# Finer interleaving of the preparation stage: statistics and normalisation in thirds, the scale chain inside the pair in front, bias parts later

## What was changed

- VectorE's statistics of images 2, 3 and 4 are taken two strips at a time (six strips to an image), and one stage earlier: image 2's between the first six turns, image 3's and 4's after steps 1, 2 and 3 of pairs 0 and 1. Their end (`bn_aggr` and what follows) comes with the last third.
- ScalarE's normalisation of images 2, 3 and 4 is done two strips at a time, after steps 0, 2 and 4. The high part of the image is made after step 5 (before: 4), the low part after the whole pair (before: step 4).
- `tap_scale` is cut in two: the diagonals are made after step 4, TensorE's `bound` follows step 5 as before, and the rest runs on VectorE ahead of the low part of step 6 (before: all of it after step 5). For pair 0 it stands ahead of `x_low(1)`.
- The batch-norm scales are made inside pair 0 (before: behind it); the split of the bias and the copy of `w2T` go from the preparation into batch 0, and TensorE waits for them in batch 1.

```diff
-    LN_AT, NORM_AT, SCALE_AT = 0, 2, 5
-    XHI_AT, XLO_AT, LN_BACK_AT = 4, 4, 5
+    LN_PARTS, NORM_PARTS = {1: 0, 2: 1, 3: 2}, {0: 0, 2: 1, 4: 2}
+    XHI_AT, SPREAD_AT, BN_AT, LN_BACK_AT = 5, 4, 2, 5
...
+        def third(k):
+            return range(k * NT // 3, (k + 1) * NT // 3)
...
-            def normalise_x(n):
+            def normalise_x(n, strips=range(NT)):
                 act.wait_ge(rstd_step, 2 * (n + 1))
-                for t in range(NT):
+                for t in strips:
...
-                last.then_inc(xn_ready, 1)
+                if NT - 1 in strips:
+                    last.then_inc(xn_ready, 1)
...
-                    if j == NORM_AT and pair + 2 <= BI:
-                        normalise_x(pair + 2)
+                    if j in NORM_PARTS and pair + 2 <= BI:
+                        normalise_x(pair + 2, third(NORM_PARTS[j]))
                     if j == XHI_AT and pair + 2 <= BI:
                         x_high(pair + 2)
-                if pair == 1:
-                    act.wait_ge(w2_turned, 2)
-                    nc.scalar.copy(w2T[:, :], pL[:, 0:TAPS]).then_inc(w2_ready, 1)
...
+                    if b == 0 and k == 1:
+                        act.wait_ge(w2_turned, 2)
+                        nc.scalar.copy(w2T[:, :], pL[:, 0:TAPS]).then_inc(w2_ready, 1)
...
+            def ln_stats(n, strips):
+                s = Steps(dve, ln_step, n, LN_STEPS, strips[0])
+                dve.wait_ge(x_loaded[n % XBUFS], 16 * (n // XBUFS + 1))
+                for t in strips:
+                    s.did(nc.vector.bn_stats(st[:, n % 2, t, :], xa[:, n % XBUFS, t, :]))
+
-            def ln(n):
+            def ln(n, strips=range(NT)):
                 i = n % 2
...
+                ln_stats(n, strips)
+                s = Steps(dve, ln_step, n, LN_STEPS, NT)
                 s.settle()
...
-            def tap_scale(pair):
+            def spread_mags(pair):
                 if pair == 0:
                     dve.wait_ge(id_loaded, 16)
                 for a in range(2):
                     dve.wait_ge(mag_ready, 2 * pair + a + 1)
                     nc.vector.tensor_scalar(dg[:, a, :], ident[0:OG * KS, 0:OG * KS], mags[:, 2 * pair + a:2 * pair + a + 1], None,
                                             ALU.mult).then_inc(mags_spread, 1)
+
+            def tap_scale(pair):
...
             for j in range(V_TURNS):
                 v_low(j)
+                if j in (1, 3):
+                    ln_stats(2, third(j // 2))
+            spread_mags(0)
+            tap_scale(0)
             x_low(1)
-            tap_scale(0)
+            ln(2, third(2))
             for pair in range(PAIRS_OG):
                 for j in range(U_PAIR):
+                    if j == U_PAIR - 1 and pair + 1 < PAIRS_OG:
+                        tap_scale(pair + 1)
                     u_low(U_PAIR * pair + j)
                     if j < V_TURNS and pair + 1 < BI:
                         v_low(V_TURNS * (pair + 1) + j)
-                    if j == LN_AT and pair + 2 <= BI:
-                        ln(pair + 2)
-                    if j == XLO_AT and pair + 2 <= BI:
-                        x_low(pair + 2)
-                    if j == SCALE_AT and pair + 1 < PAIRS_OG:
-                        tap_scale(pair + 1)
-                if pair == 0:
-                    dve.wait_ge(par_loaded, 16 * 7)
...
-                if pair == 1:
-                    split_bias()
+                    if j in LN_PARTS and pair + 3 <= BI:
+                        if LN_PARTS[j] < 2:
+                            ln_stats(pair + 3, third(LN_PARTS[j]))
+                        else:
+                            ln(pair + 3, third(2))
+                    if j == SPREAD_AT and pair + 1 < PAIRS_OG:
+                        spread_mags(pair + 1)
+                    if pair == 0 and j == 0:
+                        dve.wait_ge(par_loaded, 16 * 7)
...
+                    if pair == 0 and j == BN_AT:
+                        bn_scales()
+                if pair + 2 <= BI:
+                    x_low(pair + 2)
...
+                    if b == 0 and k == 2:
+                        split_bias()
...
-                    if j == SCALE_AT and pair + 1 < PAIRS_OG:
+                    if j == U_PAIR - 2 and pair + 1 < PAIRS_OG:
                         bound(pair + 1)
...
-            pe.wait_ge(w2_ready, 1)
-            pe.wait_ge(bias_split, 7)
...
+                        if b == 1 and k + c == 0:
+                            pe.wait_ge(w2_ready, 1)
+                            pe.wait_ge(bias_split, 7)
```

More of the change, by code:

```diff
@@ L1058, in split_bias, with bn_scales @@
                         s.settle()
+            def bn_scales():
+                s = Steps(dve, bn_step, 0, BN_STEPS, 2)
+                dve.wait_ge(bn_rstd, 1)
+                s.did(tt(bnp[:, 7:8], bnp[:, 6:7], bnp[:, 1:2], ALU.mult))
+                s.settle()
+                s.did(nc.vector.tensor_scalar(w2s, w2s, bnp[:, 7:8], None, ALU.mult))
+                s.did(stt(bnp[:, 0:1], bnp[:, 0:1], bnp[:, 7:8], bnp[:, 2:3], ALU.mult, ALU.add))
+                s.settle()
+                s.did(nc.vector.tensor_scalar(w2T[0:TAPS, :], ident[0:TAPS, 0:TAPS], bnp[:, 0:1], None, ALU.mult))
+                s.at(BN_STEPS)
             ln(0)
@@ L1071, in _ @@
                         v_low(V_TURNS * (pair + 1) + j)
-                    if j == LN_AT and pair + 2 <= BI:
-                        ln(pair + 2)
-                    if j == XLO_AT and pair + 2 <= BI:
-                        x_low(pair + 2)
-                    if j == SCALE_AT and pair + 1 < PAIRS_OG:
-                        tap_scale(pair + 1)
-                if pair == 0:
-                    dve.wait_ge(par_loaded, 16 * 7)
[L1080 to L1090, removed]
-                if pair == 1:
-                    split_bias()
+                    if j in LN_PARTS and pair + 3 <= BI:
[7 more added lines that the diff above has]
+                        dve.wait_ge(par_loaded, 16 * 7)
+                        s = Steps(dve, bn_step, 0, BN_STEPS)
+                        s.did(nc.vector.tensor_scalar(bnp[:, 5:6], bnp[:, 4:5], 1e-5, None, ALU.add))
+                        s.did(tt(bnp[:, 0:1], bnp[:, 0:1], bnp[:, 3:4], ALU.subtract))
+                    if pair == 0 and j == BN_AT:
+                        bn_scales()
+                if pair + 2 <= BI:
+                    x_low(pair + 2)
             for b in range(B):
```

## The program it belongs to

```python
# x: (4, 256, 48, 48) f32
def _ln_c(v, eps=1e-6):                      # normalise over the 256 channels
    m = jnp.mean(v, axis=1, keepdims=True); s = jnp.var(v, axis=1, keepdims=True)
    return (v - m) / jnp.sqrt(s + eps)

def _L0_conv_ref(x, w1, b1, w2, b2, bn_gamma, bn_beta, bn_mean, bn_var):
    # _attn_kernel: 7x7 convolution, dilation 2, 256 -> 128 channels, + b1, relu;
    # 1x1 convolution 128 -> 49, + b2; batch norm with given statistics; relu; softmax over 49
    attn = _attn_kernel(x, w1, b1, w2, b2, bn_gamma, bn_beta, bn_mean, bn_var)
    xp = jnp.pad(x, ((0, 0), (0, 0), (PAD, PAD), (PAD, PAD)))
    out = jnp.zeros_like(x)
    for p in range(K * K):                   # 49 shifted sums, weighted by position
        ki, kj = divmod(p, K); oi, oj = (ki * DIL, kj * DIL)
        out = out + xp[:, :, oi:oi + H, oj:oj + W] * attn[:, p][:, None, :, :]
    return out

x = x + _L0_conv_ref(_ln_c(x), ...)
t = _to_tokens(x)                            # then a two-expert FFN and a layer norm
t = t + _L0_ffn_ref(_ln_t(t), ...)
```

## Where the time went without the edit

| what | value |
|---|---|
| median of 3 runs | 1072.17 us (1070.05 to 1075.75) |
| the profiled execution's own time | 1070.16 us |
| its span | 1068.4 us |
| TensorE matmul busy | 970.3 us (91%) |
| VectorE busy | 731.8 us (68%) |
| ScalarE busy | 541.4 us (51%) |
| GpSimd busy | 144.3 us (14%) |
| mean granted TensorE clock | 0.956 |

### One profiled run, no edit

One profiled execution on the slowest core, in us unless ns is written; L12 is line 12 of the kernel. 1 busy time (PEld: TensorE's weight loads), 2 busy tenths in 40 slices (PEclk: granted clock), 3 DMA queues, 4 the chain that ended last, 5 costly groups with the idle time before them and its releaser, 6 DMA issues. The chain is left out here.

```text
span 1068.4 us, 19438 instructions
## 1 busy us (share of the span) xinstructions
PE 970.3 (91%) x7649; PEld 749.9 (70%) x7649; DVE 731.8 (68%) x1826; ACT 541.4 (51%) x963; POOL 144.3 (14%) x163
## 2 busy tenths in 40 slices
PE   2675899999999999999999835999999999999997
PEld 1565666677677666667999833777787777777776
DVE  3656545648845953655766746689888987998776
ACT  5556243344443522234455325857667685676751
POOL 1000000000010002110112201011111121112211
PEclk9878899999999999999999866999999999999999
DMA  9411111101400201022555442052133214212101
GB/s 267 146 38 44 45 45 45 50 19 52 123 23 2 81 27 52 14 46 46 164 156 172 113 131 66 3 147 60 32 85 95 61 43 135 61 31 61 42 19 45
DMA packets 89692, 77.08 MB, mean 72 GB/s; under 512 B 24604, under 2 KB 86445, under 8 KB 89502
## 3 DMA queue, kind: packets, MB, share of 16 engines
q1 hardware_dynamic: 79680, 66.32, 22.3%
q10 hardware_dynamic: 9920, 9.51, 2.9%
HBM read 46.42 MB, written 29.40 MB: 71 GB/s over the span
## 5 line engine op out<-in xcount | busy, mean ns | idle before, releaser
L1213 PE MATMUL pM<-V,U 128*128 128x368 f16 (+3 forms) x2016 | 319.4, 314 | 0.0
L1213 PEld LDWEIGHTS pM<-V,U 128*128 128x128 f16 x2016 | 194.3, 97 | 100.6
L1702 ACT ACTIVATE gf<-pH,b1c,sc 128x384 f32<-128x384 f32 x192 | 127.9, 669 | 110.0 <-issue 89.8
L1896 DVE SCALAR_TENSOR_TENSOR gl<-gf,sc,gh 128x384 f16<-128x384 f32 x192 | 146.1, 792 | 43.6 <-ACT gh L1693 43.0
L2053 PE MATMUL pY<-w2h,gh 128*128 128x256 f16 x576 | 157.0, 273 | 0.0
L2053 PE MATMUL pY<-w2l,gh 128*128 128x256 f16 x576 | 157.0, 273 | 0.0
L2053 PE MATMUL pY<-w2h,gl 128*128 128x256 f16 x576 | 157.0, 273 | 0.0
L2037 PE MATMUL pH<-xh,w1h 128*128 128x384 f16 x384 | 127.0, 331 | 6.2 <-DVE w1l L1855 5.5
L2037 PE MATMUL pH<-xl,w1h 128*128 128x384 f16 x384 | 126.8, 330 | 0.0
L2037 PE MATMUL pH<-xh,w1l 128*128 128x384 f16 x384 | 126.8, 330 | 0.0
L696 ACT CAST V<-pV 128x384 f16<-128x384 f32 x96 | 45.5, 477 | 153.7 <-PE pV L1184 153.6
(11 more groups left out here) (260 smaller groups left out, 1490.5 us busy)
## 6 DMA issues: line engine op xcount, KB each, us to landing
xa<-in_xt SPq DMA_DIRECT2D x16, 576.0 KB, 6.2
xs_scratch<-xs SPq DMA_DIRECT2D x16, 576.0 KB, 4.3
tk<-t_scratch SPq DMA_DIRECT2D x24, 384.0 KB, 3.4
out<-o SPq DMA_DIRECT2D x24, 384.0 KB, 2.7
U<-xs_scratch SPq DMA_DIRECT2D x16, 480.0 KB, 4.5
w1r<-in_ew SPq DMA_DIRECT2D x8, 512.0 KB, 4.1
w2r<-in_ew SPq DMA_DIRECT2D x8, 512.0 KB, 6.2
V<-in_w1g SPq DMA_DIRECT2D x5, 784.0 KB, 14.6
```

What stands on the lines that cost most here:

```text
L1213: return nc.tensor.matmul(out[:, :, first:end], U[:, k, hi_u, piece, :], V[:, b % 2, hi_v, k, c, :, first + TILES * d:end + TILES * d], st ...
L1702: nc.scalar.activation(gf[:, (JB * m + j) % GBUFS, :], pH[:, (JB * m + j) % HBUFS, 0:CN], ACT.Gelu, bias=b1c[:, j // FB, j % FB:j % FB + 1 ...
L1896: stt(gl[:, sl, j, :], gf[:, (JB * m + j) % GBUFS, :], scale_of(b, G_UP), gh[:, sl, j, :], ALU.mult, ALU.subtract).then_inc(g_step, 1)
```

## Measured

The edit saved 2.5% of the run time.

| | before | after |
|---|---|---|
| median | 1071.45 us (1070.05 to 1075.75, 4 runs) | 1045.71 us (1043.49 to 1048.75, 4 runs) |
| profiled execution's own time | 1070.16 us | 1043.68 us |
| its span | 1068.4 us | 1041.9 us |
| first turn of batch 0 starts at | 127.28 us | 100.60 us |
| from there to the end of the span | 941.12 us | 941.30 us |

The ratio is 0.9749, with a 95% interval of 0.9717 to 0.978: 25.7 us by the medians, where 20 were forecast. The last two lines of the table say where it comes from: all of it (26.7 us) lies ahead of batch 0, and behind it nothing changed.

What follows compares the result with a forecast made beforehand. The prediction took order, not engine capacity, to bound the preparation: pair 0 minus 8, pairs 1 and 2 minus 11, pair 3 minus 1, start minus 2, 22 us in all; taking off 20 gave 1052 us, range 1045 to 1062.

Steps and rivals of the forecast that it cites:

- That the preparation's gain reaches the end: From batch 0's first turn, about 127.3 us, TensorE is almost always busy, so what the preparation gains should reach the end.
- That order and not any engine's capacity bounded the preparation: Preparation: no engine is full, one stands behind another's long work; TensorE's largest wait is 18.0 us for the diagonals.
- That the instructions are the same, and so busy time stays, with only their places moved: Preparation: instructions keep number and size, but for their splitting, so busy time stays and only places move.
- the 20 us at which pairs 1 and 2 were put: Pairs 1 and 2 go from 25 and 26 us to about 20, minus 11 together.
- The bound itself: VectorE's busy time of 17.43 us in pair 2, taken as the floor just under pairs 1 and 2.
- Pair 0 was put at 21 us: Pair 0, with its batch-norm wait, goes from some 29 us to 21, minus 8.
- Pair 3 gained 1.3 us (forecast 1): Pair 3 starts without a slow clock, minus 1 us.
- the start 2.1 (forecast 2): Start of the preparation: the low part of image 1 leaves the first scale's chain, minus 2 us.
- The 2 us kept back for new waits: Of 22 us summed, 20 are taken off, for waits appearing elsewhere, as for the next image's low part at pair's end.
- The scale chain: Preparation: most of the scale chain, with the image's low part, goes behind work TensorE has already been given.
- The way to slower that was named: Near 35 us, image 3's statistics and batch-norm parameters stall VectorE on late loads, plus new pair-end waits: 1078 us; slower 0.02.

## Looking back

### Why the direction was right and the size too small

The change took the kernel from 1071.45 to 1045.71 us (ratio 0.9749, 0.9717 to 0.978). The forecast was 1052, a gain of 20.

**The main cause** is the order of work on VectorE and ScalarE in front of what TensorE waits for in the preparation. Batch 0 now starts at 100.60 us in place of 127.28, and from there to the end the two kernels take 941.30 and 941.12 us. The largest part is the order at each pair's end, in front of TensorE's sum over the diagonals of the scale. With the next image's split alone put back to its old place ahead of the diagonals, batch 0 started 14.6 us later (some 3.5 of them from a later DMA in that execution); with the diagonals alone put back after step 5, 9.1 us; with both, and the old order at the start, 16.4. So either old piece brings back most of the loss. With statistics and normalisation in one piece again it started 7.7 us later, with the bias parts behind pairs 0 and 1 again 6.1. These do not add up exactly (16.4, 7.7 and 6.1 make 30.2, not 26.7), since each part put back lengthens waits and lowers the clock that the others share; how much of the overlap is the clock was not measured. Each start is read from one traced execution.

**That the preparation's gain reaches the end** held, to 0.2 us.

**That order and not any engine's capacity bounded the preparation** held: in pair 1 no engine's busy time reached 19 us of 25.45, and with the order changed the pair takes 18.21, with TensorE busy for 13.78, VectorE for 15.49 and ScalarE for 15.10.

**That the instructions are the same, and so busy time stays, with only their places moved** is the step that failed, and with it the 20 us at which pairs 1 and 2 were put, "a little above VectorE's 17.43". It held for VectorE (731.8 us over the whole span before, 731.0 after) and ScalarE (541.4 and 541.2), but not for TensorE: its busy time in the four pairs fell from 66.58 to 54.08 us. The forecast had read the granted clock of 0.70 in pair 1 and priced it only for pair 3, at 1 us. The clock follows the waits: in the kernel before it was 0.81, 0.70, 0.90 and 0.90 in the four pairs, in the changed one 1.00 in all from its first record, at 34.15 us, on. That it is a cause of its own, and no mere companion, was shown without touching any order: matmuls that nobody reads, put into TensorE's waits of the kernel before, started batch 0 8.0 us earlier (median 1066.0 against 1073.43 us in those runs), with a clock that had risen to only 0.93 in pairs 0 to 2. How much of the changed kernel's 26.7 us is clock and how much is waiting can't be read more sharply than 12.5 us less busy and 12.1 us less idle, as a slow tap step also delays the two engines behind it.

The bound itself was wrong too, apart from the clock. The 17.43 us are VectorE's busy time around pair 2 of the kernel before, with the statistics of image 4 and the split of the bias in it, and the change takes both out of that pair: the statistics go to pair 1 and the split to batch 0. Cut at the same points, VectorE was busy for 17.27 us in pair 2 before and 12.93 after; in pair 1 it went from 14.66 to 15.49. So no engine stood at 17.43 us in either pair. That the place of the statistics and the normalisation counts without any help of the clock shows in pair 2 with them in one piece again: at a granted 1.00, as in the changed kernel, it took 20.30 us in place of 18.23, with VectorE busy for 15.34.

**The terms.** Pair 0 was put at 21 us and took 20.42. Pairs 1 and 2 were put at 20, a little above VectorE's 17.43, and took 18.21 and 18.23: this is the largest term missed, 3.6 us. How the 3.6 us divide between the clock and the bound that was too high was not measured. Pair 3 gained 1.3 us (forecast 1), the start 2.1 (forecast 2). The 2 us kept back for new waits were not called for, and pair 0 gave 1 us more than forecast (29.42 to 20.42): the wait for the next image's low part at the pair's end came, at 1.1 us twice, but the 18.2 us hold it.

**The scale chain.** The forecast said that most of it goes behind work that TensorE already has. Only the diagonals moved, past step 5's low parts. The chain from the sum to the table runs on VectorE directly ahead of step 6's low part, where it had run before, and TensorE still waits for its last operation, 0.6 to 1.3 us at the end of each of pairs 0 to 2.

**The way to slower that was named**, a stall on late loads, is real and small here. The changed kernel's VectorE waited 1.5 us for the batch-norm parameters and 1.2 us for image 3 in pair 0; TensorE lost 1.2 us by it. It is also the least steady part: over the traces of kernels that want both early, the two waits came to 2.7, 3.3, 6.4 and 0 us.

### What to carry to other kernels

When three engines pass work in a ring and each runs in program order, look for the long piece that stands in front of the small one the ring waits for: here 1.75 us of low part, with a wait of 1.40 us for its high part, put back in front of 0.45 us of diagonals made the preparation some 11 us longer. Look for all such pieces at once, since one that stays can keep most of the loss (14.6 and 9.1 us for one piece each, 16.4 for both and the start). Price a removed TensorE wait at the wait plus the slow matmuls behind it, read from the clock column or from the duration of a known shape: here the two halves were about equal (12.1 and 12.5 us). When a change moves work from one stage to another, count each engine's busy time anew for every stage before taking it as a bound. When a change acts in one early stage, judge it by where the next stage starts, since later stages can move the total by more than the change (950.8 against 941.3 us for the same work).

### What the runs showed of the hardware

TensorE's clock went between two levels. In the kernel before it was 1.00 from its first record, at 36.7 us, to 46 us, with one wait of 0.88 us and then one of 1.78 us (44.75 to 46.53 us). In the next 7.4 us, which end in a wait of 3.48 us, the mean was 0.56, and it was 0.50 and 0.51 in the busy stretches behind:

```profile
35.60:46.00 10.40, 8.27 (x58) 7.56 (x56) 7.35 (x22) 8.78 (x17) 1.87 (x4) 1.00 0.25 80
46.00:53.40 7.40, 3.52 (x14) 2.92 (x14) 5.75 (x9) 5.05 (x7) 0.00 (x0) 0.56 0.10 26
53.50:57.20 3.70, 3.67 (x10) 3.09 (x10) 1.48 (x7) 0.00 (x0) 0.00 (x0) 0.50 0.90 245
61.30:67.50 6.20, 6.20 (x23) 5.91 (x23) 2.34 (x6) 1.28 (x2) 0.00 (x0) 0.51 0.00 0
```

These are 1.2 and 2.4 GHz: eight tap matmuls took 2.77 us at the lower level and 1.46 at the higher. The Trainium skill, in "TensorE: Matmul & The Clock Gate", section "What's actually happening", states that the throttled state is the default and that activity releases it, with 1.2 and 2.4 GHz as the two states; the rows agree, 0.50 and 1.00.

A granted clock of 1.00 is not proof of fast matmuls where the trace has no record of the clock yet. In the first microseconds of the changed kernel's pair 0 the column says 1.00, and the eight tap matmuls at 29.87 us took 2.92 us, as long as the same eight at 61.37 us in the kernel before, where the column says 0.51:

```profile
29.87:33.00 3.13, 3.13 (x11) 2.93 (x12) 3.01 (x12) 0.17 (x1) 0.00 (x0) 1.00 1.01 270
```

The first record of the clock in that trace stands at 34.15 us, and the column takes what lies ahead as 1.00. The eight tap matmuls at 33.55 us took 1.79 us and the next eight, at 35.67 us, 1.49.

The same wait does not always end at the same clock. Ahead of batch 0 TensorE waited 1.88 to 2.04 us in the kernel before, in the changed one and in four of the others named here. Behind it the first 21 products of batch 0 took 3.34 us in the kernel before and after, but 5.01 with the order at the pair's end undone, 5.02 with the split alone and also with the diagonals alone put back, and 5.88 with the added matmuls. In that last kernel the clock had been 1.00 from 100 to 117 us, and from 119 to 124 us it was 0.50:

```profile
115.00:117.00 2.00, 1.52 (x10) 1.27 (x8) 1.56 (x2) 0.80 (x1) 0.00 (x0) 1.00 0.00 0
120.00:122.00 2.00, 2.00 (x9) 1.08 (x8) 1.02 (x3) 0.48 (x1) 0.00 (x0) 0.50 0.00 0
```

Why it fell there and not in the kernel before and the changed one was not shown. These 1.7 to 2.5 us lie behind the start of batch 0, so its start does not count them.
